# Key side of a cross-attention: place of the context transposes, and form of a weight cast

### Which function is being tuned?

```python
# second cross-attention, key half (q, k, v are (b, 64, 512))
kh = jnp.einsum('bcn,oc->bon', k, Wk).reshape(b, HEADS, DIM_HEAD, -1)
vh = jnp.einsum('bcn,oc->bon', v, Wv).reshape(b, HEADS, DIM_HEAD, -1)
kh = jax.nn.softmax(kh, axis=-1)
context = jnp.einsum('bhdn,bhen->bhde', kh, vh)
# first feed-forward, weights
w_mean = jnp.mean(jnp.abs(w))
w_q = jnp.clip(jnp.round(w / (w_mean + EPS)), -1.0, 1.0)
```

### What was edited?

Within a step of the key side the context transposes of the next tile are issued ahead of the gathering product instead of behind it. The cast of the rounded weights to bf16 is written as a multiply by 1 and an add in place of two adds.

```diff
@@ ternary (GpSimd)
                 pool.wait_ge(clip_ok, v + 1)
                 wait(pool, turn_in[v % 2], turned_by(v - 2))
-                pool.tensor_scalar(st[v % 2][:, 0:w], r, -ROUND, 0.0, ALU.add, ALU.add).then_inc(cast_ok, 1)
+                pool.tensor_scalar(st[v % 2][:, 0:w], r, 1.0, -ROUND, ALU.mult, ALU.add).then_inc(cast_ok, 1)
@@ loop of TensorE
                     if t < TILES:
                         turn(t, c, 0)
                         turn(t, c, 1)
+                    if c == 1 and t + 1 < TILES:
+                        if t == CAST:
+                            pe.wait_ge(inv_ok, 1)
+                        context(t + 1)
                     if c > 0 and t < TILES:
                         gather(t, c - 1)
                     if c == 0 and t > 0:
                         gather(t - 1, NC - 1)
-                    if c == 1 and t + 1 < TILES:
-                        if t == CAST:
-                            pe.wait_ge(inv_ok, 1)
-                        context(t + 1)
                     if c == 2 and t > 0:
                         matrix(t - 1)
```

### What did one profiled run look like?

How to read it: one execution, slowest core, us unless ns; L and a number is a source line. 1 busy time by engine, 2 the same in 40 slices (tenths; PEclk the granted TensorE clock), 3 DMA queues, 4 the chain that set the end, 5 groups by cost and what they waited for, 6 DMA issues and landing times. The chain is left out here.

```text
span 747.3 us, 17878 instructions
## 1 busy us (share of the span) xinstructions
PE 684.4 (92%) x6709; PEld 351.9 (47%) x6736; DVE 590.8 (79%) x958; ACT 491.4 (66%) x885; POOL 394.2 (53%) x343
## 2 busy tenths in 40 slices
PE   7899999999977777699999988999999999987997
PEld 3454455454545555544444434444444444433643
DVE  6878788988744677769999869799899899886455
ACT  4878867676724666566767727787787887874440
POOL 2000009999953666432212318878878888753224
PEclk9999999999998999999999999999999999999999
DMA  6234646466324232004433320000000000015606
GB/s 172 81 115 158 200 171 169 122 157 156 101 66 136 67 81 71 22 17 72 80 74 59 73 39 1 1 2 1 1 1 1 1 2 1 1 36 76 116 1 225
DMA packets 92600, 54.72 MB, mean 73 GB/s; under 512 B 76964, under 2 KB 76964, under 8 KB 92516
## 3 DMA queue, kind: packets, MB, share of 16 engines
q1 hardware_dynamic: 91764, 53.06, 28.3%
q10 hardware_dynamic: 752, 0.52, 0.4%
HBM read 32.00 MB, written 4.19 MB: 48 GB/s over the span
## 5 line engine op out<-in xcount | busy, mean ns | idle before, releaser
L1452 POOL TENSOR_TENSOR query_qn<-query_eq,query_rq 128x1024 f32<-128x1024 f32 x64 | 122.0, 1906 | 33.1 <-DVE query_rq L1383 31.4
L695 ACT ACTIVATE keys_ek<-keys_psK,keys_mk 128x512 f32<-128x512 f32 x128 | 86.9, 684 | 37.6 <-DVE keys_mk L545 35.7
L545 DVE TENSOR_REDUCE keys_mk<-keys_psK 128x2 f32<-128x1024 f32 x64 | 77.8, 1218 | 16.7 <-PE keys_psK L754 16.5
L1374 DVE TENSOR_REDUCE query_mq<-query_psQ 128x16 bf16<-128x1024 f32 x64 | 75.4, 1178 | 15.5 <-PE query_psQ L1540 15.5
L1380 DVE TENSOR_REDUCE query_lq<-query_eq 128x16 f32<-128x1024 f32 x64 | 77.3, 1207 | 2.1 <-ACT query_eq L1471 1.8
L1471 ACT ACTIVATE query_eq<-query_psQ 128x1024 f32<-128x1024 f32 x64 | 65.6, 1026 | 13.4 <-PE query_psQ L1552 13.4
L1561 PE MATMUL query_psX<-all_ident,query_qn 128*128 128x128 f32 x512 | 69.9, 279 | 0.4 <-ACT query_qT L1478 0.4
L765 PE MATMUL keys_psT<-all_ident,keys_ek 128*128 128x128 f32 x512 | 69.9, 280 | 0.0
L777 PE MATMUL keys_psG<-keys_eT,keys_cT 128*64 128x512 f32 x256 | 69.0, 617 | 1.0 <-issue 0.9
L765 PEld LDWEIGHTS keys_psT<-all_ident,keys_ek 128*128 128x128 f32 x512 | 54.8, 141 | 27.8 <-issue 20.0
L1478 ACT ACTIVATE query_qT<-query_psX 128x1024 f32<-128x1024 f32 x64 | 65.9, 1029 | 0.3 <-PE query_psX L1561 0.2
(11 more groups left out here) (284 smaller groups left out, 1474.7 us busy)
## 6 DMA issues: line engine op xcount, KB each, us to landing
all_ring<-in_L_ffn_w_down_dram SPq DMA_DIRECT2D x8, 688.0 KB, 4.7
all_ring<-in_L_ffn_w_gate_dram SPq DMA_DIRECT2D x10, 512.0 KB, 4.9
all_ring<-in_L_ffn_w_up_dram SPq DMA_DIRECT2D x10, 512.0 KB, 4.0
all_x_res<-in_x_dram SPq DMA_DIRECT2D x4, 1024.0 KB, 6.6
att_ctx_n<-in_ctx_dram SPq DMA_DIRECT2D x16, 256.0 KB, 2.9
out_dram<-all_x_res SPq DMA_DIRECT2D x16, 256.0 KB, 2.4
all_cf<-in_ctx_dram SPq DMA_DIRECT2D x15, 256.0 KB, 2.7
att_w_nat<-in_L_ffn_W_dram SPq DMA_DIRECT2D x4, 256.0 KB, 3.9
```

The lines of the kernel that those rows point to most:

```text
L545: dve.tensor_reduce(mk[:, c, :], psK[c % 2][:, :, :], X, ALU.max, negate=True).then_inc(mk_ok, 1)
L695: act.activation(ek[t % 2][b][:, c, :], psK[c % 2][:, b, :], ACT.Exp, bias=mk[:, c, b:b + 1], accum_out=le[t % 2][:, b, c:c + 1]).then_inc ...
L1374: dve.tensor_reduce(mq[g % 2][:, :, 0:HEADS], psQ[g % 2][:, :, :].rearrange("p b (h d) -> p b h d", d=D), X, ALU.max, negate=True).then_in ...
L1452: pool.tensor_tensor(qn[m % 2][:, :, :], eq[m % 3][:, :, :], rq[m % 2][:, :].unsqueeze(2).broadcast_to([P, 2 * HEADS, D]), ALU.mult).then_ ...
```

### How long did it take before?

| what | us |
|---|---|
| time, median of 3 | 745.33 (744.64 to 747.0) |
| profiled execution, its own time | 749.21 |
| its span in the trace | 747.3 |
| TensorE busy, whole span | 684.4 (92%) |
| GpSimd busy, whole span | 394.2 (53%) |
| TensorE busy in 140 to 160 us, of 20 | 20.00 |
| TensorE busy in 180 to 200 us, of 20 | 20.00 |
| GpSimd busy in 140 to 160 us, of 20 | 19.50 |
| GpSimd busy in 180 to 200 us, of 20 | 19.50 |
| VectorE busy in 140 to 160 us, of 20 | 16.54 |

### Did it help?

About level: a run takes 0.44% less time than it did.

The kernel took 743.05 us after the change (median of 15, 741.03 to 745.71) against 746.44 us of the kernel before in the same comparison (median of 15). The ratio is 0.9956 with a 95% interval of 0.9941 to 0.9970, so the change saves about 3.3 us (2.2 to 4.4). The profiled execution has a span of 743.0 us.

A forecast was written before the change was run, and what follows sets the result against it. The prediction took TensorE to bound the key side, with only idle time to win. From 745.33 us it took off about 0.9 for the reorder and nothing for the cast: 744.4 us, between 742.4 and 746.8.

The forecast's parts named there:

- main case: Whole kernel: time within 0.3% of the kernel before, forecast 744.4 us from 745.33; chance 0.72.
- faster by over 0.3%: Whole kernel: a gain of more than 0.3%; chance 0.22.
- only idle time could be won on a busy TensorE: Key side: TensorE is busy throughout and the reorder removes none of its work, so at most 0.9 us can be won.
- one change of operand form less: TensorE, each key-side tile: the move perhaps saves a few tenths beyond the 0.9 us.
- The wait for gT: Ahead of a tile's first gathering product: four transposes would cover the wait; all idle time there is 0.9 us.
- The price of the cast: GpSimd: about 1.24 us for 1024 columns against 3750 ns with two adds, freeing some 40 us.
- none of the cast's time lies on the path: End of key side: last cast ends at 213.66 us, the stage at 221.27 behind TensorE, so freed GpSimd time gains nothing.
- The slower way: Faster casts delay context loads; TensorE waits about half a microsecond in nine tiles from 7 on, about 749 us; slower: 0.06.

### Why was the prediction right in its range and wrong in its main case?

The measured cause: with the change the key side, the first stage, took 197.83 us in place of 201.03, and of those 3.2 us about 2.2 come from joining two runs of transposes on TensorE, of the exponentials and of the next tile's context, in each of 15 tiles (2.47 us from the first transpose to the next keys in place of 2.62), and about 1.0 from a covered wait: gT, ScalarE's copy of the last gathering products of a tile, has to be done before the first gathering product (exponentials times context) of the next. The whole kernel is 0.44% faster (ratio 0.9956, 0.9941 to 0.9970).

- The range, 742.4 to 746.8 us, held the 743.05 us, in part by luck: it was laid around 745.33 us for the kernel before, so its lower end left room for a gain of 2.9 us, less than the 3.3 measured; the kernel before took 746.44 us in the comparison. The main case, within 0.3%, did not come; faster by over 0.3% had been given 0.22.
- The step that failed is that only idle time could be won on a busy TensorE. The move was said to be worth 0.9 us at most, perhaps with a few tenths from one change of operand form less in each tile: the mechanism was named, and its size was wrong. The change of form was given a few tenths and left out of the sum; it is worth 0.15 us in every tile, 2.2 us in all. With the context transposes put where they cover the wait but join no run, and the old cast, the key side fell by 0.96 us only; with the new cast and 13 of the 15 groups joined to the transposes of another step it was 2.87 us shorter than with the new cast alone.
- This could have been read from the trace before. A run of eight transposes took 1.02 us to the next group and a run of four 0.59 us: 0.11 us for each and about 0.15 us for each run. A gathering product took 0.91 us to the matrix products, which have its array shape of 128 x 64, and 1.01 us to keys or transposes, which have another. The prediction took a TensorE that was busy in all of 20 us for one without anything to win; the recorded busy time has no gap where a run starts up.
- The wait for gT was right: 0.9 us of idle time before, 0.1 after (about 1.0 us from start to start), 0.96 us when it was covered alone.
- The price of the cast, now a multiply and an add, was right within 0.14 us: 1.24 us was expected for 1024 columns and 1.10 measured, some 40 us freed and 43.2 measured (394.2 - 351.0).
- That none of the cast's time lies on the path was right for the old order and wrong for the new one. With the cast alone changed the kernel took 1.0010 of the time (0.9996 to 1.0025). With the order alone changed the key side took 199.01 us, 1.18 us more than with both, since TensorE reached the last tile while GpSimd was in its last slow cast: a VectorE operation took 2.60 us and ended 0.03 us after that cast, and TensorE waited for what hung on it. With the fast cast the same operation took 0.17 us. Whole times do not resolve this 1.2 us (0.9962 for the order alone, 0.9956 for both); the stage in the traces does.
- The slower way, faster casts that crowd the loads and make TensorE wait, did not come: GpSimd waited 0.7 us for the DMA ahead of the casts, and between 28 and 206 us TensorE showed no idle time ahead of the keys and the context transposes, which need the loaded context, and 0.1 us ahead of the gathering products.

A gathering product had 0.10 us less to the next group where that group has its array shape (0.91 against 1.01). The Trainium skill, "TensorEngine Tiling (Array Packing)", section Tiling Modes, says that changing the tiling mode drains TensorE; the trace agrees, with these 0.10 us. No run separated the shape from the kind of work that changes with it, so what is shown is the price of the break, not its origin.

### What carries over to other kernels?

On a TensorE that is busy throughout, read the distance from start to start of neighbouring groups, and compare runs of different length of one kind: what a run costs beyond its instructions (0.15 us here) was won back by putting groups of one array shape side by side, which needs that no buffer or wait forbids it. Work put between a producer's copy and the product that needs it also covers the wait, and taking it away uncovers it: with the gathering product put between two halves of each run of transposes the key side took 18.2 us more, 8.7 in waits and 9.5 in breaks. A change on an engine off the path should be judged in the new order, not in the old one, since the order decides whether its last instruction is met.

### What did the runs show of the hardware that was not expected?

A GpSimd cast from f32 to bf16 written as two adds took 3750 ns for 1024 columns, and as a multiply and an add 1099 ns, the same operands and types.

A VectorE operation of 16 columns was, as the times have it, held until a GpSimd operation had ended: it ended at 213.69 us in the kernel before, at 211.66 with the order alone changed and at 212.85 with the old cast and the context transposes moved ahead of the keys, each time 0.03 us after GpSimd's last cast (213.66, 211.63 and 212.82). Without a cast beside it, it took 0.17 us. The Trainium skill, "SBUF — State Buffer", section "SBUF: two separate sides", says that VectorE and GpSimd share a pair of ports as an exclusive lock: a GpSimd operation, or a VectorE operation in a two-port mode or with two SBUF inputs, whichever starts first, gets it for the whole instruction and fully blocks the other. The trace agrees, with 0.17 us against 1.44, 1.60 and 2.60. Not every VectorE operation is held: during the same cast of the kernel before (208.81 to 213.66 us) a reciprocal of 8 columns took 0.19 us and copies of 512 columns 0.69. The held operation has one SBUF input; that it ran in a two-port mode is not shown.

In a run of 128 x 128 transposes the transposes start 0.11 us apart although each is recorded with 0.28 us, and the weights of a group joined to the run begin to load 0.11 us ahead of its first product (123.44 against 123.55); behind a product of another array shape the load starts with the product (both at 126.55).
